# GpSimd holds its last two tile additions of a pair until VectorE has added the pair's last two tiles

**Profile.** The page is one execution under the profiler, slowest core; times in us unless marked ns, Lnnn a source line. Parts: engine busy times, 40 slices in busy tenths (PEclk is TensorE's granted clock), DMA queues, the critical chain, the costliest instruction groups (busy, mean ns, idle before and its releaser), DMA issues.

```text
span 814.4 us, 13040 instructions
## 1 busy us (share of the span) xinstructions
PE 794.9 (98%) x4368; PEld 484.8 (60%) x4369; DVE 501.3 (62%) x918; ACT 342.8 (42%) x646; POOL 361.8 (44%) x259
## 2 busy tenths in 40 slices
PE   8999999999999999999999979999999999999998
PEld 4444355554555555455544446766557999999655
DVE  4887867777786878687777376647212333334254
ACT  3555456655655666566555311121111333333110
POOL 2100045858696786858688932301661000000364
PEclk9999999999999999999999989999999999999999
DMA  3105700000100010000020011591522222222243
GB/s 118 40 26 187 233 1 1 2 27 1 29 1 27 1 27 1 7 22 1 27 66 27 14 60 32 163 330 58 188 90 66 91 91 96 90 90 84 78 143 116
DMA packets 52373, 55.99 MB, mean 69 GB/s; under 512 B 8922, under 2 KB 47460, under 8 KB 52324
## 3 DMA queue, kind: packets, MB, share of 16 engines
q1 hardware_dynamic: 49092, 46.82, 18.4%
q0 software_dynamic: 3072, 8.39, 3.2%
q10 hardware_dynamic: 160, 0.14, 0.0%
HBM read 36.60 MB, written 18.67 MB: 68 GB/s over the span
## 4 chain that ended last, share of the span: by engine, by line
PE 88%; issue 4%; POOL 3%; DVE 2%; ACT 2%; DMA 0%; DVEq 0%; POOLq 0%; SPq 0%; ACTq 0%
PE bank L1117 14%; PE bank L933 12%; PE bank L958 11%; PE bank L1182 10%; PE bank L804 10%; PE bank L1132 7%; PE bank L892 6%; PE bank L1191 5%; PE bank L938 4%; PE bank L1024 2%; PE bank L876 2%; POOL acc L704 2%; PE bank L1172 1%; ACT prob L1298 1%; PE bank L953 1%
## 5 line engine op out<-in xcount | busy, mean ns | idle before, releaser
L1298 ACT ACTIVATE prob<-bank,zero 128x512 f32<-128x512 f32 x256 | 160.9, 684 | 75.5 <-PE bank L938 73.0
L1513 DVE TENSOR_REDUCE mx<-bank 128x1 f32<-128x512 f32 x256 | 164.3, 685 | 45.6 <-PE bank L892 44.3
L704 POOL TENSOR_TENSOR acc<-acc,prob 128x1024 f32<-128x1024 f32 (+1 forms) x72 | 179.4, 2492 | 10.3
L958 PE MATMUL bank<-prob,vn 128*64 128x512 f32 x512 | 121.1, 602 | 0.0
L1117 PE MATMUL bank<-xfT,w12s 128*128 128x512 f32 x256 | 117.1, 603 | 0.8 <-ACT xfT L1356 0.8
L766 POOL DMA_INDIRECT slot_result<-slot_results,posi x32 | 31.2, 974 | 160.3 <-DMA slot_results<-yo 148.4
L696 POOL TENSOR_TENSOR acc<-prob 128x1024 f32<-128x1024 f32 x16 | 41.4, 2589 | 118.7 <-ACT prob L1298 97.2
L1182 PE MATMUL bank<-xsT,w_slot 128*128 128x128 f32 x752 | 91.9, 275 | 1.0 <-ACT xsT L1390 1.0
L1182 PEld LDWEIGHTS bank<-xsT,w_slot 128*128 128x128 f32 x752 | 89.2, 191 | 6.0 <-ACT xsT L1390 1.6
L1117 PEld LDWEIGHTS bank<-xfT,w12s 128*128 128x128 f32 x256 | 49.4, 194 | 51.3 <-issue 50.0
L1380 ACT ACTIVATE hidden_units<-bank 128x512 f32<-128x512 f32 x32 | 19.1, 597 | 132.4 <-PE bank L1117 132.4
(11 more groups left out here) (173 smaller groups left out, 1122.6 us busy)
## 6 DMA issues: line engine op xcount, KB each, us to landing
w12r<-in_L_ffn_routed_w SPq DMA_DIRECT2D x32, 256.0 KB, 4.1
slot_rows<-zrow SPq DMA_DIRECT2D x47, 128.0 KB, 1.8
xsl<-slot_rows SPq DMA_DIRECT2D x47, 128.0 KB, 2.0
slot_results<-yo SPq DMA_DIRECT2D x47, 128.0 KB, 1.7
w3r<-in_L_ffn_routed_w SPq DMA_DIRECT2D x16, 256.0 KB, 3.5
rec<-row_sum_reciprocals SPq DMA_DIRECT2D x28, 128.0 KB, 2.9
xin<-in_x SPq DMA_DIRECT2D x16, 128.0 KB, 2.0
w12s<-in_L_ffn_shared_w SPq DMA_DIRECT2D x2, 1024.0 KB, 6.7
```

The costliest lines, as they stand in the source:

```text
L704: g.tensor_tensor(acc[rows, c, :, :], acc[rows, c, :, :], prob[rows, n % PROBS, :, :], ALU.add).then_inc(summed, 1)
L958: last = mm_(o_bank(i, c)[rows, :], vn[:, kt, b, (2 * j + h) * DH:(2 * j + h + 1) * DH], prob[:, n % PROBS, h, :], start=(s == 0), stop=(s ...
L1298: a(prob[rows, held % PROBS, h, :], bank[2 * (n % 2) + h][rows, :], ACT.Exp, bias=bias[rows, :])\
L1513: v.tensor_reduce(mx[:, h, t, c:c + 1], ring_bank(u)[:, :], AX.X, ALU.max).then_inc(ring_used, 1)
```

**Old kernel.**

| what | value |
|---|---|
| time, median of 3 runs | 820.43 us (819.67 to 824.2) |
| profiled execution: its own time | 816.15 us |
| profiled execution: span | 814.4 us |
| TensorE busy | 794.9 us (98%) |
| VectorE busy | 501.3 us (62%) |
| GpSimd busy | 361.8 us (44%) |
| ScalarE busy | 342.8 us (42%) |
| chain that ended last: TensorE / GpSimd / VectorE | 88% / 3% / 2% |

**Reference program.**

```python
q = l2norm(q) * q_scale
k = l2norm(k) * k_scale
sim = jnp.einsum('bhid,bhjd->bhij', q, k) * SCALE
sim = jnp.where(full_mask, sim, max_neg)
attn = jax.nn.softmax(sim.astype(jnp.float32), axis=-1).astype(sim.dtype)
out = jnp.einsum('bhij,bhjd->bhid', attn, v)
out = out.transpose(0, 2, 1, 3).reshape(b, m, INNER)
return layer_norm(out @ Wo, ln_o_w, ln_o_b)
...
x = x + _L0_xattn_ref(...)
x = x + _L0_ffn_ref(_layernorm(x, axis=-1), ...)
```

**Change tried.** GpSimd's additions of the right half ran through four tiles in a loop, each as soon as its exponentials were there. Now the last two of the four also wait until `tail_ready` counts the third addition of VectorE for this pair, that of the pair's last two tiles. The order of GpSimd's additions is as before.

```diff
             add_last(i, 0, LEFT_TAIL, LEFT_SUMMED)
-            for s in range(BOTH + 3, BOTH + 7):
-                add_more(i, 1, s)
+            add_more(i, 1, BOTH + 3)
+            add_more(i, 1, BOTH + 4)
+            pool.wait_ge(tail_ready, TAILS * (i + 1))
+            add_more(i, 1, BOTH + 5)
+            add_more(i, 1, BOTH + 6)
             add_last(i, 1, TAILS, SUMS)
```

**Effect.** The kernel needs nearly the same time, 0.39% less.

Over 20 runs of each kernel the changed one takes 818.34 us (median; 815.75 to 826.62), the kernel before 821.42 us (816.83 to 827.83). The ratio is 0.9961, with a 95% interval of 0.9942 to 0.9980: about 3.2 us saved, with an interval of 1.6 to 4.8 us.

A forecast was written before the change was run, and what follows sets the result against it. The prediction took TensorE, busy nearly all the time in the attention, as the bound, so only its waits count. Gain 3.8 us less 2.2 us gives 1.6 us saved, 818.8 us, range 815.5 to 822.5.

The forecast's parts named there:

- GpSimd's first two additions end before VectorE starts, so VectorE's takes 1.21 us: Pair end: GpSimd's first two additions end near 236.3, VectorE starts at 237.11; its last addition takes 1.21, not 2.89 us.
- The waits go, worth 3.8 us: Pair ends: TensorE's six waits for VectorE's copy of the maxima, 3.8 us in total, go.
- GpSimd ends about 1.1 us later in a pair, and the sums over `acc` just fit: Pair end: GpSimd ends near 245.9 instead of 244.8; TensorE's sums start near 246.05, so this barely fits.
- The ring of exponentials has room: Buffer of exponentials in the attention: has room for GpSimd's delay, as next tiles are wanted well after; no size given.
- The last pair gives back about 2.2 us: Last pair: GpSimd ends near 469.8 instead of 467.55; layer norm and TensorE wait for it, costing about 2.2 us.
- The sum, 1.6 us saved: Whole kernel: 3.8 us gained less 2.2 us given back, 1.6 us saved, giving 818.8 us.
- The way to a slower end, 0.6 us lost at the sums seven times and more clock lost in the longer gap: Pair ends: GpSimd late, TensorE waits 0.6 us seven times, loses clock after the last; about 825 us; slower chance 0.13.

**Why the prediction was nearly right, and where it was off.**

The main cause of the outcome is that VectorE's last addition of a pair no longer waits for a GpSimd addition. In the profiles it went from 2.89 to 1.22 us in pairs two to seven, the copy of the maxima behind it came in time, TensorE's six waits for that copy went, and the pairs moved from 44.83 to 44.14 us apart (one took 45.97 us, by a collision told below). With the wait kept in the first seven pairs and taken out of the last, the kernel was 4.35 us ahead when TensorE entered the next stage, and its ratio was 0.9946 (0.9917 to 0.9975). With the wait in the last pair alone the six waits were back, and the kernel was slower than before (1.0034, 1.0008 to 1.0060). So the net saving, 818.34 us instead of 821.42 and a ratio of 0.9961, is the gain of the first seven pair ends less what the last one gives back.

Point by point:

- *GpSimd's first two additions end before VectorE starts, so VectorE's takes 1.21 us.* This held: 1.22 us. It needs both of the other two additions out of the way. With the wait put behind the first of these two, one GpSimd addition was still running when VectorE's came, VectorE's took 2.91 us, as in the kernel before, and no difference in time to the kernel before was measured (ratio 0.9986, 0.9964 to 1.0008). The Trainium skill has this in "SBUF — State Buffer", section "Who interferes with whom": a VectorE instruction with two SBUF inputs contends with a GpSimd instruction that reads SBUF, the ports they share are "an exclusive lock", and "Issue order, not op shape, decides who blocks". That run's trace agrees: 2.91 us is the rest of GpSimd's addition (1.82 us) and about the 1.2 us that VectorE needs alone.
- *The waits go, worth 3.8 us.* The mechanism was right and the size a little small. The list of waits counts about 0.65 us each, from the modelled end of the matmul before. But the starts of these groups of matmuls tell more. In the third pair of the kernel before the group that waits for the copy starts 240.66 - 239.62 = 1.04 us behind the one ahead of it:

```profile
239.62 0.40 PE L933 MATMUL bank<-q_hi,k_lo 64*128 64x512 f32 x2
240.66 0.50 PE L938 MATMUL bank<-neg_max,ones_r 64*128 64x512 f32 x2 [0.65 <-DVE neg_max L1533]
```

  In the changed kernel nothing holds it, and it starts 0.23 us behind:

```profile
238.46 0.40 PE L936 MATMUL bank<-q_hi,k_lo 64*128 64x512 f32 x2
238.69 0.40 PE L941 MATMUL bank<-neg_max,ones_r 64*128 64x512 f32 x2
```

  So TensorE lost 0.81 us at each of these waits. After the loss told in the next point 0.70 us a pair were left (44.83 - 44.13, with the wait taken out of the last pair); six pairs made 4.2 us and the end of the first pair 0.1, together 4.3 us.
- *GpSimd ends about 1.1 us later in a pair, and the sums over `acc` just fit.* The delay held: GpSimd ended 8.73 us behind the start of VectorE's addition instead of 7.66. The fit failed, by little: the sums came late in every pair. In the kernel before they start about 1.9 us behind the end of GpSimd's last addition, in the changed one 0.14 or 0.15 us, in all seven pairs, and 0.2 us later behind TensorE's own matmuls (2.93 to 2.95 us instead of 2.72 or 2.73). The list of waits shows only three of these, of 0.15 us. With GpSimd's last two tile additions cut to one column each the sums were on time and the pairs 43.90 us apart: the freed addition is worth about 0.9 us a pair, and GpSimd's lateness takes about 0.2 of them back.
- *The ring of exponentials has room.* This held: in neither profile does ScalarE, which writes the ring, have a listed wait for GpSimd.
- *The last pair gives back about 2.2 us.* This held in GpSimd's chain, which got 2.14 us longer (8.65 us instead of 6.51), and it held where it was isolated: with the wait in the last pair alone TensorE's gap grew by 2.05 us. In the profiled execution of the change the gap grew by 1.09 us only, because of a collision that went the other way there (told below).
- *The sum, 1.6 us saved.* Measured are 3.2 us, with an interval of 1.6 to 4.8, and 818.34 us against the 818.8 forecast. That the time came so near is in part luck: the forecast started from 820.43 us, the median of 3 runs, where 20 runs give 821.42. By the terms above, 4.3 less 2.1, the sum is 2.2 us. The rest is within the interval; whether some of it is more than noise is open. One candidate is TensorE's clock behind the gap: with no wait in the last pair, the stretch behind the gap ran at a granted clock of 0.84 instead of 0.70 and was 1.4 us shorter, but one execution of each kernel can't tell that from chance.
- *The way to a slower end, 0.6 us lost at the sums seven times and more clock lost in the longer gap.* The first half came at a third of its size: 0.2 us late in each of seven pairs, some 1.4 us that the freed addition more than paid for. The second did not come: the granted clock behind the longer gap was 0.70, as before.

**What to carry to other kernels.**

When an instruction of VectorE with two SBUF inputs takes over twice its usual time, look for a GpSimd instruction that was running when it came: one in flight costs its whole remainder (1.82 us here), so the wait that clears the way has to stand ahead of the addition that would still be running, and one place later is worth nothing. Such a wait pays where a faster engine waits behind VectorE and GpSimd has slack (here it was 0.2 us short in each pair, and the wait still paid 0.70); in the last round, where GpSimd's own chain sets the start of the next stage, leave it out (816.41 us instead of 818.34, though that difference is not resolved by these runs). And size a wait by the distance between starts, not by the idle time alone, when the ends of the engine's instructions are modelled: the list gave 0.65 us for a loss of 0.81, and left out four of seven losses of 0.2.

**What the runs showed of the hardware beside that.**

Two more collisions of VectorE and GpSimd went one way or the other by hundredths of a microsecond. In the middle of a pair VectorE's multiplication of `on` and GpSimd's first addition of the right half start at nearly the same moment. In the kernel before VectorE won in the six pairs where they met, and GpSimd's addition took 2.89 to 2.92 us instead of 2.4, as in this pair:

```profile
357.62 0.68 DVE L1566 TENSOR_TENSOR on<-o_raw,rec 128x512 f32<-128x512 f32 x1
```

```profile
357.63 2.91 POOL L696 TENSOR_TENSOR acc<-prob 128x1024 f32<-128x1024 f32 x1 [7.60 <-ACT prob L1298]
```

In the profiled execution of the changed kernel GpSimd was 0.03 us ahead once, and TensorE waited behind VectorE:

```profile
354.35 2.36 POOL L696 TENSOR_TENSOR acc<-prob 128x1024 f32<-128x1024 f32 x1 [7.60 <-ACT prob L1301]
```

```profile
354.38 2.88 DVE L1569 TENSOR_TENSOR on<-o_raw,rec 128x512 f32<-128x512 f32 x1
...
358.23 0.50 PE L895 MATMUL bank<-k_hi,q_hi 64*128 64x512 f32 x2 [1.75 <-DVE k_lo L1506]
```

That is the 1.8 us wait for `k_lo`; this pair took 45.97 us, the others 44.14, and none of the four experiments' profiles has it. The other collision is between the last `xf` of the second layer norm and GpSimd's addition to `xres`, which a transfer releases. In the kernel before GpSimd's addition began 0.40 us behind the first of two `xf` (at 478.92), and the second `xf` was blocked. In the changed kernel it began 0.43 us behind, the second `xf` was ahead, and the two of them took 0.73 us in place of 1.81:

```profile
479.25 1.49 DVE L1438 TENSOR_SCALAR xf<-x,mv,rs 128x256 f32<-128x256 f32 x1
479.32 1.26 POOL L683 TENSOR_TENSOR xres<-xres,lno 128x512 f32<-128x512 f32 x1 [0.44 <-DMA xres<-in_x]
```

```profile
478.32 0.73 DVE L1441 TENSOR_SCALAR xf<-x,mv,rs 128x256 f32<-128x256 f32 x2 [1.14 <-POOL rs L647]
478.75 1.43 POOL L683 TENSOR_TENSOR xres<-xres,lno 128x512 f32<-128x512 f32 x1 [0.46 <-DMA xres<-in_x]
```

That is why the gap there grew by 1.09 us and not by 2.1. In the profiles of the four experiments the two `xf` took 1.68 to 1.70 us, so this was luck of one execution.

The longer last stage comes from ScalarE, which stood still for 10.9 us between two of its activations near the end. The lines are from the changed kernel and from the one with the wait one tile later:

```profile
785.24 0.60 ACT L1383 ACTIVATE hidden_units<-bank 128x512 f32<-128x512 f32 x1 [4.56 <-issue]
796.78 1.09 ACT L1383 ACTIVATE hidden_units<-bank 128x512 f32<-128x512 f32 x2 [10.94 <-PE bank L1120]
```

```profile
798.54 1.08 ACT L1383 ACTIVATE hidden_units<-bank 128x512 f32<-128x512 f32 x2 [10.92 <-PE bank L1120]
```

Elsewhere in that stage it mostly stands still for 4.56 us between them. All profiled executions but that of the kernel before show it, at the same place, and with it TensorE's 2.6 us wait for `hidden_units`. Its cause is open: the trace names TensorE as the releaser, whose matmuls for the first of these activations were done by 790.4 us in the changed kernel, 6 us before. It explains why the profiled execution of the kernel before was shorter than that of a faster kernel; so the profiles are compared up to the last stage only.
